# A two-layer transformer block on one core: the work ahead of the first batches reordered between the engines, and the batch loop written out

### What does this kernel compute?

```python
def _layernorm(x, axis=-1, eps=1e-05):
    m = jnp.mean(x, axis=axis, keepdims=True)
    v = jnp.var(x, axis=axis, keepdims=True)
    return (x - m) / jnp.sqrt(v + eps)

def _L0_attn_ref(x, W_qkv, temp, W_out, b_out):      # HEADS = 16
    w = (x @ W_qkv.T).reshape(B, N, h, d).transpose(0, 2, 1, 3)
    norm = jnp.sqrt(jnp.sum(w * w, axis=-2, keepdims=True))
    w_normed = w / jnp.maximum(norm, 1e-12)
    logits = jnp.sum(w_normed * w_normed, axis=-1) * temp[None, :, :]
    Pi = jax.nn.softmax(logits, axis=1)
    Pi_n = Pi / (jnp.sum(Pi, axis=-1, keepdims=True) + 1e-08)
    dots = jnp.einsum('bhn,bhnd->bhd', Pi_n, w * w)[:, :, None, :]
    attn = 1.0 / (1.0 + dots)
    out = -(w * Pi[..., None]) * attn
    out = out.transpose(0, 2, 1, 3).reshape(B, N, D)
    return out @ W_out.T + b_out

def _L0_ffn_ref(x, weight, disha):                   # disha is 64 x 256
    result = jnp.einsum('bsd,od->bso', x, weight)
    pooled = x.reshape(*x.shape[:-1], x.shape[-1] // 64, 64).sum(axis=-2)
    return result + pooled @ disha

x = x + _L0_attn_ref(_layernorm(x, axis=-1), L0_attn_W_qkv, L0_attn_temp, L0_attn_W_out, L0_attn_b_out)
x = x + _L0_ffn_ref(_layernorm(x, axis=-1), L0_ffn_weight, L0_ffn_disha)
```

### What does the change do?

It gives the batches after the second the same code as before but without the loop. Ahead of them it moves work between engines and changes the order of some queues: TensorE runs 44 transposes of the identity before the first real one and 10 more ahead of the first xn; ScalarE loads its table at once and forms the row sums of W_qkv; the variance of batch 0 moves from GpSimd to VectorE, which also normalises half of its tiles; the widening matrices are built first; statistics of batch 1 are used in halves; the folding of the feed-forward weight goes behind the first coefficients, and parts of the softmax ahead of its split and of statistics; the coefficient steps of batch 1 go between the hops of the attention of batch 0; two weight loads move to SyncE's queue. Left out below are the declarations of semaphores and buffers, and the calls of run_steps without their engine.

```diff
@@ -61,8 +61,10 @@
     assert CH == 2 and GROUPS == 4 and PAIRS == 4 and HALF == 512 and D == 256
 
     RING = 4
+    WARM, WARM_AGAIN = 44, 10
     FIRST, LAST = -2, B + 2
-    LOOP = (2, 2 + (B - 2 - 2) // RING * RING)
+    FILL = 2
+    FIRST_ACT = 2
 
     with ExitStack() as ctx:
         def sb(name, shape, dt=F32):
@@ -235,14 +242,9 @@
             if not isinstance(value, int) or value > 0:
                 eng.wait_ge(semaphore, value)
 
-        def run_steps(eng, step, start, end=LAST):
-
-            for i in range(start, LOOP[0]):
-                step(i, i % RING)
-            with eng.Fori(LOOP[0], LOOP[1] - RING + 1, RING) as i0:
-                for k in range(RING):
-                    step(i0 + k, (LOOP[0] + k) % RING)
-            for i in range(LOOP[1], end):
+        def run_steps(step, start, end=LAST):
+
+            for i in range(start, end):
                 step(i, i % RING)
 
         def half(buf, h):
@@ -279,6 +281,9 @@
                             sp.wait_ge(x_loaded[b - 1], 16)
                         sp.dma_start(x_tok[:, (s + 2) % RING], x_dram[b]).then_inc(x_loaded[(s + 2) % RING], 16)
                         if isinstance(b, int) and b == 1:
+                            sp.wait_ge(first_loaded, 16)
+                            sp.dma_start(raw_f[:], ffn_weight.rearrange("(c p) d -> p c d", p=P)).then_inc(f_loaded, 16)
+                            sp.dma_start(raw_o[:], w_out.rearrange("(c p) d -> p c d", p=P)).then_inc(o_loaded, 16)
                             small_loads()
                 if there(i - 2):
                     b = i - 2
@@ -353,8 +358,15 @@
                                         ALU.pow).then_inc(rstd_ready, 1)
 
 
-            pool.wait_ge(first_stats_ready, 1)
-            half_rstd(0, 0, ln1_stats, ln1, first_chain, first_rstd, slice(0, HT))
+            def first_power(h, ready):
+
+                ts = slice(h * HT, (h + 1) * HT)
+                pool.wait_ge(first_var, h + 1)
+                nc.gpsimd.tensor_tensor(ln1["rstd"][:, 0, ts], ln1["var"][:, 0, ts], neg_half[:, ts],
+                                        ALU.pow).then_inc(ready, 1)
+
+            first_power(0, first_rstd)
+            first_power(1, rstd1_ready)
 
             def step(i, s):
 
@@ -391,9 +403,11 @@
 
             def first_steps():
 
-                half_rstd(0, 0, ln1_stats, ln1, ln1_chain, rstd1_ready, slice(HT, TILES))
+                pool.wait_ge(second_stats_half, 1)
+                half_rstd(0, 1, ln1_stats, ln1, second_chain, second_rstd, slice(0, HT))
+                pool.sem_inc(ln1_chain, 5)
                 pool.wait_ge(stats1_ready, 2)
-                half_rstd(1, 1, ln1_stats, ln1, ln1_chain, rstd1_ready)
+                half_rstd(1, 1, ln1_stats, ln1, ln1_chain, rstd1_ready, slice(HT, TILES))
                 pool.wait_ge(xn_ready, 2)
                 pool.wait_ge(stats1_ready, 3)
                 half_rstd(2, 0, ln1_stats, ln1, ln1_chain, rstd1_ready)
@@ -407,17 +421,20 @@
                 pool.wait_ge(xn_ready, 6)
                 add_bias(2)
 
-            pool.wait_ge(stats1_ready, 1)
             first_steps()
-            run_steps(pool, step, 2)
+            run_steps(step, FILL)
 
         @block.scalar
         def _(act):
             act.dma_start(raw_q[:], w_qkv.rearrange("(c p) d -> p c d", p=P)).then_inc(q_loaded, 16)
             act.dma_start(raw_d[:], disha).then_inc(d_loaded, 16)
-            act.wait_ge(first_loaded, 16)
-            act.dma_start(raw_f[:], ffn_weight.rearrange("(c p) d -> p c d", p=P)).then_inc(f_loaded, 16)
-            act.dma_start(raw_o[:], w_out.rearrange("(c p) d -> p c d", p=P)).then_inc(o_loaded, 16)
+
+            act.wait_ge(const_chain, 4)
+            nc.scalar.activation(table_probe[:], ones[:, 0:1], ACT.Copy)
+            act.wait_ge(q_loaded, 16)
+            for c in range(CH):
+                nc.scalar.activation(z_scaled[:, c], raw_q[:, c], ACT.Copy, scale=-1.0 / D,
+                                     accum_out=q_negmean[:, c:c + 1]).then_inc(q_summed, 1)
 
             def weight_hi(n, dst, src, scale=1.0):
                 act.wait_ge(wt_staged, n + 1)
@@ -480,9 +497,7 @@
             def normalise(b, q, slot, h):
 
                 reach(act, xt_staged, 2 * (b - 1) + h + 1)
-                if isinstance(b, int) and b == 0 and h == 0:
-                    act.wait_ge(first_rstd, 1)
-                elif h == 0 or (isinstance(b, int) and b == 0):
+                if h == 0 or (isinstance(b, int) and b == 1):
                     reach(act, rstd1_ready, b + 1)
                 for t in range(h * HT, (h + 1) * HT):
                     ins = nc.scalar.activation(xn[:, t], x_tok[:, slot, t], ACT.Copy,
@@ -499,31 +514,38 @@
                 nc.scalar.activation(expd, shifted[:], ACT.Exp).then_inc(exp_ready, 1)
 
 
+            def first_normalise(h, ready):
+
+                act.wait_ge(ready, 1)
+                for t in range(h * HT, h * HT + FIRST_ACT):
+                    ins = nc.scalar.activation(xn[:, t], x_tok[:, 0, t], ACT.Copy, scale=ln1["rstd"][:, 0, t:t + 1])
+                ins.then_inc(xn_ready, 1)
+
+            first_normalise(0, first_rstd)
             weight_hi(0, wq_hi[:], acc[:, 0], 2.0)
-            normalise(0, 0, 0, 0)
-            normalise(0, 0, 0, 1)
             staged_hi(xt_staged, 1, half(xt_hi, 0), xt_hi_ready)
+            first_normalise(1, rstd1_ready)
             staged_hi(xt_staged, 2, half(xt_hi, 1), xt_hi_ready)
             for g in range(GROUPS):
                 save_w(0, 0, g)
-            weight_hi(1, wf_hi[:], spread[:, 0:512], 2.0)
-            weight_hi(2, wo_hi[:], spread[:, 512:1024])
+            weight_hi(1, wo_hi[:], spread[:, 512:1024])
             staged_hi(xt_staged, 3, half(xt_hi, 0), xt_hi_ready)
             save_rows(0)
 
             act.wait_ge(xn_ready, 3)
             normalise(1, 1, 1, 1)
             save_w(1, 1, 0)
+            weight_hi(2, wf_hi[:], spread[:, 0:512], 2.0)
             exponents(0)
             staged_hi(xt_staged, 4, half(xt_hi, 1), xt_hi_ready)
             pi_high(0)
             save_w(1, 1, 1)
             save_pi_rows(0)
             own_rowsums(0)
+            normalise(2, 0, 2, 0)
             save_w(1, 1, 2)
             save_w(1, 1, 3)
             u_high(0, 0)
-            normalise(2, 0, 2, 0)
             save_rows(1)
             u_high(0, 1)
             staged_hi(xt_staged, 5, half(xt_hi, 0), xt_hi_ready)
@@ -609,7 +631,7 @@
                 dve.wait_ge(disha_t, 1)
                 dve.wait_ge(f_loaded, 16)
                 folded = raw_f[:].rearrange("p c (q r) -> p c q r", r=R)
-                dt_view = spread[:, 512:512 + CH * R].rearrange("p (c r) -> p c r", r=R)
+                dt_view = spread[:, 0:CH * R].rearrange("p (c r) -> p c r", r=R)
                 for c in range(CH):
                     nc.vector.tensor_tensor(folded[:, c], folded[:, c],
                                             dt_view[:, c].unsqueeze(1).to_broadcast([P, D // R, R]),
@@ -621,14 +643,14 @@
 
                 dve.wait_ge(consts_ready, 1)
                 nc.vector.tensor_reduce(head_sel[:], ident[:].rearrange("p (g h) -> p h g", h=H), AX.X,
-                                        ALU.add).then_inc(f_chain, 1)
+                                        ALU.add).then_inc(widen_chain, 1)
                 nc.vector.tensor_reduce(strip_sel[:], ident[:].rearrange("p (j w) -> p j w", w=STRIP), AX.X,
-                                        ALU.add).then_inc(f_chain, 1)
-                dve.wait_ge(f_chain, CH + 3)
+                                        ALU.add).then_inc(widen_chain, 1)
+                dve.wait_ge(widen_chain, 1)
                 nc.vector.tensor_copy(widen_all[:].rearrange("p c (h e) -> p c h e", e=DH),
                                       head_sel[:].rearrange("p (c h) -> p c h", c=CH).unsqueeze(3)
                                       .to_broadcast([P, CH, HC, DH])).then_inc(widen_ready, 1)
-                dve.wait_ge(f_chain, CH + 4)
+                dve.wait_ge(widen_chain, 2)
                 dve.wait_ge(widen_ready, 1)
                 for j in range(STRIPS):
                     nc.vector.tensor_scalar(widen[:, j], widen_all[:], strip_sel[:, j:j + 1], None,
@@ -802,50 +824,89 @@
                         second_stats(i - 1, (s - 1) % 2, 2 * k)
                         second_stats(i - 1, (s - 1) % 2, 2 * k + 1)
 
+            def first_half_var(h, between):
+
+                ts = slice(h * HT, (h + 1) * HT)
+                nc.vector.tensor_tensor(ln1["diff"][:, 0, ts], ln1_stats[:, 0, ts, 1], ln1_stats[:, 0, ts, 4],
+                                        ALU.subtract).then_inc(first_chain, 1)
+                nc.vector.scalar_tensor_tensor(out=ln1["m2"][:, 0, ts], in0=ln1_stats[:, 0, ts, 2], scalar=D * LN_EPS,
+                                               in1=ln1_stats[:, 0, ts, 5], op0=ALU.add,
+                                               op1=ALU.add).then_inc(first_chain, 1)
```

(108 more changed lines are left out.)

### Where does the old version spend its time?

The page is one execution under the profiler, slowest core; times in us unless marked ns, Lnnn a source line. Parts: engine busy times, 40 slices in busy tenths (PEclk is TensorE's granted clock), DMA queues, the critical chain, the costliest instruction groups (busy, mean ns, idle before and its releaser), DMA issues.

```text
span 412.2 us, 8850 instructions
## 1 busy us (share of the span) xinstructions
PE 382.2 (93%) x2926; PEld 348.0 (84%) x2926; DVE 337.4 (82%) x823; ACT 289.0 (70%) x632; POOL 305.9 (74%) x314
## 2 busy tenths in 40 slices
PE   0787599999999999999999999999999999998886
PEld 0565588989898998989898998989898998987775
DVE  3688889798888898798888898798888886777874
ACT  1496679596877969596877969596877969383430
POOL 3306498969788888969788888969788888864542
PEclk9999999999999999999999999999999999999999
DMA  7610020220405050220505050320505020202022
GB/s 252 198 53 2 1 97 7 110 98 25 180 2 204 2 202 4 108 95 14 190 0 204 0 196 7 109 95 13 191 0 204 0 103 1 103 2 102 2 102 104
DMA packets 6230, 34.82 MB, mean 84 GB/s; under 512 B 896, under 2 KB 1856, under 8 KB 2368
## 3 DMA queue, kind: packets, MB, share of 16 engines
q1 hardware_dynamic: 5312, 33.69, 21.8%
q10 hardware_dynamic: 896, 0.85, 0.7%
HBM read 17.76 MB, written 16.78 MB: 84 GB/s over the span
## 4 chain that ended last, share of the span: by engine, by line
PE 85%; DVE 8%; ACT 3%; issue 2%; DMA 1%; DVEq 0%; ACTq 0%; SPq 0%
PE acc L982 43%; PE acc L971 20%; PE stage L933 13%; PE logit L1018 4%; PE spread L1044 3%; PE logit L933 2%; DMA x_tok<-in_L_attn_x_dram 1%; DVE x L770 1%; DVE x1t_lo L589 1%; DVE xt_lo L589 1%; ACT xt_hi L428 1%; DVE ln_stats L658 1%; DVE u_ch L740 1%; DVE u_lo L746 1%; DVE ln_stats L779 1%
## 5 line engine op out<-in xcount | busy, mean ns | idle before, releaser
L334 POOL TENSOR_TENSOR x<-x,z_scaled 128x512 f32<-128x512 f32 x60 | 78.1, 1316 | 15.8 <-ACT z_scaled L456 15.8
L321 POOL TENSOR_TENSOR u_lo<-u_ch,u_hi 128x1024 fp32r<-128x1024 f32 x29 | 69.8, 2408 | 15.7 <-ACT u_hi L446 15.7
L326 POOL TENSOR_TENSOR x_tok<-x_tok,bias 128x2048 f32<-128x2048 f32 x16 | 73.9, 4622 | 0.0
L428 ACT ACTIVATE x1t_hi<-stage 128x1024 fp32r<-128x1024 f32 x31 | 31.9, 1030 | 36.3 <-PE stage L933 36.2
L982 PE MATMUL acc<-wo_hi,u_hi 128*128 128x256 f32 x256 | 54.2, 293 | 3.2 <-DVE u_lo L746 2.3
L352 POOL TENSOR_TENSOR ln_rstd<-ln_var,neg_half 128x8 f32<-128x8 f32 (+1 forms) x33 | 53.2, 1611 | 2.6
L770 DVE TENSOR_TENSOR x<-x_tok,acc 128x512 f32<-128x512 f32 x64 | 42.2, 677 | 15.6 <-PE acc L982 15.6
L982 PE MATMUL acc<-wf_hi,x1t_hi 128*128 128x256 f32 x256 | 54.3, 293 | 0.1
L488 ACT ACTIVATE xn<-x_tok,ln_rstd 128x256 f32<-128x256 f32 x124 | 53.0, 508 | 0.3 <-POOL ln_rstd L352 0.3
L982 PE MATMUL acc<-wf_hi,x1t_lo 128*128 128x256 f32 x256 | 51.6, 283 | 0.0
L982 PE MATMUL acc<-wo_hi,u_lo 128*128 128x256 f32 x256 | 51.5, 283 | 0.0
(11 more groups left out here) (102 smaller groups left out, 913.7 us busy)
## 6 DMA issues: line engine op xcount, KB each, us to landing
x_tok<-in_L_attn_x_dram SPq DMA_DIRECT2D x15, 1024.0 KB, 5.6
out_dram<-x SPq DMA_DIRECT2D x15, 1024.0 KB, 4.2
x_tok<-in_L_attn_x_dram SPq DMA_DIRECT2D x2, 512.0 KB, 6.1
out_dram<-x SPq DMA_DIRECT2D x2, 512.0 KB, 2.6
raw_q<-in_L_attn_W_qkv_dram ACTq DMA_DIRECT2D x1, 256.0 KB, 5.6
raw_f<-in_L_ffn_weight_dram ACTq DMA_DIRECT2D x1, 256.0 KB, 8.3
raw_o<-in_L_attn_W_out_dram ACTq DMA_DIRECT2D x1, 256.0 KB, 8.6
bias<-in_L_attn_b_out_dram SPq DMA_DIRECT2D x1, 128.0 KB
```

The lines of the kernel that those rows point to most:

```text
L321: nc.gpsimd.tensor_tensor(u_lo[:, c], u_ch[:, c], u_hi[:, c].bitcast(F32), ALU.subtract).then_inc(u_lo_ready, 1)
L326: nc.gpsimd.tensor_tensor(x_tok[:, slot], x_tok[:, slot], bias[:].unsqueeze(1).to_broadcast([P, TILES, D]), ALU.add).then_inc(biased, 1)
L334: nc.gpsimd.tensor_tensor(x1[:, q, pair], x1[:, q, pair], z_scaled[:, pair], ALU.add).then_inc(out_ready, 1)
```

### What were the times without the change?

| | us |
|---|---|
| median of 3 runs | 414.16 (414.09 to 416.48) |
| the profiled execution | 413.92 |
| its span | 412.2 |
| TensorE matmul busy in the span | 382.2 (93%) |
| VectorE busy | 337.4 (82%) |
| ScalarE busy | 289.0 (70%) |
| GpSimd busy | 305.9 (74%) |
| TensorE waited for the centred W_qkv, one wait | 9.3 |
| TensorE busy from 60.00 to 84.00 | 24.00 |

### What was predicted before the run?

From about 57 us on TensorE was taken to bound the kernel, at 23.22 us a step, so only an earlier start of that regime counted: 414.16 - 2.4 = 411.8 us, range 409.6 to 413.6.

### Did it help?

Faster: a run takes 0.85% less time than it did.

| | before | after |
|---|---|---|
| median, us | 415.65 (414.09 to 417.48, 11 runs) | 412.13 (411.50 to 413.72, 11 runs) |
| ratio, 95% interval | | 0.9915 (0.9897 to 0.9933) |
| the profiled execution, us | 413.92 | 413.41 |
| its span, us | 412.2 | 411.7 |
| mean granted clock of TensorE in it | 0.999 | 0.983 |

What follows compares the result with a forecast made beforehand.

Steps and rivals of the forecast that it cites:

- writing out the batches gives 0 us: Batches formerly in the loop: TensorE's chain already steps in 23.22 us inside the loop and across its exit, so 0 us.
- The rival named as strongest: Twelve batches formerly in the loop: starved instruction fetch costs 0.4 us each, kernel takes 416.6 us; no separate chance given.
- the fast pace comes forward: First transposes of xn: dummy transposes bring TensorE's fast pace earlier, about 0.9 us at each half of xn.
- VectorE's own work sets the coefficients: First coefficients: VectorE loses 2.4 and 0.8 us, gains 1.8; they end about 3.3 us earlier, at about 24 instead of 27.29.
- moving the widening matrices is worth its 2.4 us: VectorE before the first coefficients: widen_weights, moved into its idle start, counted as about 2.4 us lost from its work.
- the softmax comes about 2.5 us earlier: Softmax after the first coefficients: only about 2.5 us of their 3.3 us remain, as folding and its split now follow them.
- the four coefficient steps of batch 1 between the sums and u cost 0.9 us: VectorE, between the sums and u of channel half 1: four small steps now lie there, 0.9 us.
- the lead at project_y is 2.4 us: project_y, the first product with W_out: released at about 45.5 us instead of 47.84, a shift of 2.4 us.
- it then runs through to the end undiminished: Behind project_y the order is as before, so the whole 2.4 us shift reaches the end of the kernel.

### Why the time fell, and where the prediction was right and wrong

The main cause of the measured gain of 3.5 us (415.65 to 412.13 us, ratio 0.9915) is that the beginning ends earlier: the first product with W_out starts at 43.92 us instead of 47.84. From there on TensorE sets the pace, and a batch takes 23.22 us in both kernels at the full clock, so the lead runs through but for what the clock takes. Two parts carry the lead. With the dummy transposes taken out alone the first product with W_out started at 45.79 us and the kernel took 415.05 us (ratio 0.9973); with them as the only change to the old kernel it took 414.46 us (0.9965). Against the 415.92 us of the old kernel timed beside them the two parts alone save 0.9 and 1.5 us, 2.3 together, and the whole 3.5 beside its own; the intervals are about 1 us wide to either side, so whether the parts need each other is not shown.

The traces show the path to the first coefficients of batch 0. VectorE needs the squares of W_qkv's product for them, and these come by TensorE and ScalarE: normalised rows, transposes, products, squares. In the old kernel VectorE came to the coefficients at 26.3 us, 0.3 us after the squares; in the new one it waits 1.46 us for them, until 21.3. The path starts with the first half of the normalised rows. In the kernel before:

```profile
10.89 1.69 ACT L488 ACTIVATE xn<-x_tok,ln_rstd 128x256 f32<-128x256 f32 x4
```

In the changed kernel:

```profile
9.60 0.91 ACT L521 ACTIVATE xn<-x_tok,ln_rstd 128x256 f32<-128x256 f32 x2 [2.39 <-POOL ln_rstd L365]
9.60 0.62 DVE L849 TENSOR_SCALAR xn<-x_tok,ln_rstd 128x256 f32<-128x256 f32 x2 [1.13 <-POOL ln_rstd L365]
```

The rows are done 2.1 us earlier: 0.5 as the deviation is there at 9.56 us instead of 10.08, with the variance on VectorE, 0.8 as ScalarE no longer splits W_qkv ahead of them, 0.8 as two engines share them. The first transposes start 2.0 us earlier by it, with the dummies (10.65 us) and without (10.62) alike, against 12.64.

Point by point:

- That writing out the batches gives 0 us was right. With the loop put back into the changed kernel it took 412.60 us (0.9927), and the step stayed at 23.22 us. The rival named as strongest, a longer program that starves the engines' instruction fetch at 0.4 us a batch, did not show.
- That the fast pace comes forward was right in kind: eight transposes take 1.07 us instead of 1.97. Taking out the dummies moved the coefficients back by 1.9 us, close to the forecast of 0.9 at each half of the normalised rows. That it fits so well is partly luck: 0.9 us lay at the first eight transposes, but only 0.4 at the second eight (1.40 against 1.05 us), and 0.9 at the products in between, which the forecast left out, less 0.3 in a wait.
- That VectorE's own work sets the coefficients was wrong, and here lies the term that was mis-sized. The forecast summed what VectorE loses and gains (2.4 for the widening matrices, plus 0.8, less 1.8 us), about 1.4, and with the dummies 3.3 us at the coefficients; measured were 5.0, of which 3.1 without any dummies. These 3.1 us lie on the path over TensorE: 2.0 at the start of the first transposes, and 0.9 as the fast pace comes at 17.6 us instead of 21.9. The variance and the four normalisations, charged to VectorE as a cost of 1.8 us, brought about 1.3 of the 2.0.
- That moving the widening matrices is worth its 2.4 us was wrong in size. With it alone put back the coefficients came 0.6 us later, as VectorE had a wait of 1.46 us for the squares, which took in most of the work.
- That the softmax comes about 2.5 us earlier was too little: its last step, the low part of the result, starts at 30.23 us instead of 35.23, so the 5.0 us of the coefficients came through it whole.
- That the four coefficient steps of batch 1 between the sums and u cost 0.9 us was, taken net, wrong in sign. They lengthen that stretch by 0.5 us (2.33 against 1.84), but with them put ahead of the sums the kernel took 414.21 us (0.9951) and project_y started 2.6 us later, because their input comes late: ScalarE ends the squares at 38.81 us, VectorE is ready for the sums at 37.43.
- That the lead at project_y is 2.4 us was too small; it was 3.9. That it then runs through to the end undiminished failed in the profiled run: 1.2 us were left at 341 us. The prediction had no term for the clock behind the first transposes. In the changed kernel it fell to 0.50 from 33 to 36 us and from 44 to 50 us, after stretches with TensorE half idle, and the second of them cost 2.7 us. With 37 dummy transposes in three of its waits the clock read 1.00 from 28 to 52 us, 338.80 us took the place of 341.17, and the kernel took 410.59 us, four runs.
- The time itself, 411.8 us against 412.13, fell close by luck, because two misses met. The gain was under-sized by 1.1 us, and the base of the sum, a median of three runs at 414.16 us, lay 1.5 us below the median of eleven. The old kernel loses clock too, only not in the execution whose trace was read: in runs with a mean granted clock of 0.998 it took 413.77 to 414.18 us, at 0.984 from 417.14 to 417.77.

Compared at like clock, the gain is about what project_y shows: at 0.994 to 0.996 the old kernel, in 25 further runs of it, took 415.4 us and the new one 412.0 (medians of 8 and 6 runs), below 0.986 it was 417.6 against 413.3 (5 and 4 runs). What stays open is what each edit of the order is worth alone: but for the widening matrices and the coefficient steps of batch 1 none was put back by itself, and the shares above are read from the traces.

### What carries over to other kernels?

Once one engine runs without a gap at a constant step, a change to the beginning is worth the shift of the first instruction of that regime: read that shift, and look for what can change the step, here the granted clock. Ahead of it, add up the path that ends last and not the busy time of one engine: here 1.8 us of work put onto VectorE were booked as a cost and helped bring TensorE's start forward by 2.0 us. Work moved off an engine counts only down to its next wait for another engine, so follow it to that wait (2.4 us moved, 0.6 us gained); and before a small step is charged as a cost, look at when its input is there. A trace is one execution: ask which of the runs' times it stands for before its total is used as the base of a sum.

### What did the hardware show beyond the expected?

TensorE ran at half pace at the start although the granted clock in the rows reads 1.00. In the kernel before, the eight transposes at 12.64 us took 1.97 us and those at 26.05 us took 1.09, with 1.00 in every stretch between; in the changed kernel the dummies' pace went from 6 in the microsecond at 3 to 12 in the one at 6, without a mark in the clock:

```profile
3.00:4.00 1.00, 1.00 (x6) 1.00 (x6) 0.00 (x0) 0.00 (x0) 1.00 0.93 231
...
6.00:7.00 1.00, 1.00 (x12) 1.00 (x11) 0.00 (x0) 0.00 (x0) 1.00 1.09 443
```

These are stretches of the changed kernel for the instructions on spread alone: transposes in brackets, clock in the third column from the end. The Trainium skill, "TensorE: Matmul & The Clock Gate", section "Seeing it yourself", warns that the clock's trace events have been "observed to be unreliable". These rows agree: at the start the duration of like instructions tells the pace, and the clock column does not. Later, from 33 to 36 us, clock and durations agree: a pair of 512-column products starts every 0.85 us or so instead of every 0.46.

The same program also takes its half clock stretches differently from run to run: eleven runs of the changed kernel have mean clocks of 0.983 (four runs, 413.17 to 413.72 us), 0.988 (one, 412.02) and 0.995 or 0.996 (six, 411.50 to 412.17). A stretch with TensorE half idle is not always followed by a half clock either. With the four coefficient steps put ahead of the sums TensorE was busy for the same 2.18 us between 28 and 32 us as in the changed kernel, and the clock read 1.00 on to 36 us, where the changed kernel had 0.50 from 33 us. What decides between the two, no run here shows.
